# An attention step: the next rows normalised directly behind the join of the rotated parts

### Which function is being tuned?

```
h = h + attention(layernorm(h))        # 16 heads, rotary parts, causal softmax, then @ Wc
h = h + moe(layernorm(h))              # 8 experts, each takes its 512 best tokens
...
q = concat([q_c, rope(q_e)]);  k = concat([k_c, rope(k_e)])
scores = q @ k.T * scale;  att = softmax(where(causal, scores, -inf))
y = (att @ v) @ Wc
```

### What was edited?

In VectorE's part of a step, `norm1` is issued directly behind `join`, with the wait that precedes it in one step (for the reciprocal roots that GpSimd computes). `split_k` and `low_v` follow it. No instruction is added or taken away, and the other engines' code is the same.

```diff
                     add_attention(o)
                 if has_front:
                     join(n)
-                    split_k(n)
-                if has_v:
-                    low_v(at(b, 1), (r + 1) % 4)
                 if has_root:
                     ve.wait_ge(first_root, ROOT_OPS)
                 if has_next:
                     norm1(at(b, 3))
+                if has_front:
+                    split_k(n)
+                if has_v:
+                    low_v(at(b, 1), (r + 1) % 4)
                 if has_conv:
```

### What did one profiled run look like?

One profiled execution on the slowest core, in us unless ns is written; L12 is line 12 of the kernel. 1 busy time (PEld: TensorE's weight loads), 2 busy tenths in 40 slices (PEclk: granted clock), 3 DMA queues, 4 the chain that ended last, 5 costly groups with the idle time before them and its releaser, 6 DMA issues.

```text
span 443.0 us, 10750 instructions
## 1 busy us (share of the span) xinstructions
PE 390.9 (88%) x4061; PEld 251.1 (57%) x4067; DVE 326.7 (74%) x741; ACT 236.5 (53%) x365; POOL 211.1 (48%) x162
## 2 busy tenths in 40 slices
PE   5988498899889988667998889999999999999992
PEld 3434165666566666455443447575767676767572
DVE  1878958788878887767888777777777777757531
ACT  2634456766676667413300077575757575858530
POOL 3200633355435544419910455757585648472423
PEclk9999769999999999765899999999999999999998
DMA  8925523354324654000050171827273737372413
GB/s 275 337 59 134 164 49 73 62 101 68 71 59 96 73 73 62 13 26 1 0 197 2 49 240 50 226 62 223 59 217 66 201 87 211 74 191 60 47 13 36
DMA packets 55608, 45.48 MB, mean 103 GB/s; under 512 B 35121, under 2 KB 51506, under 8 KB 54962
## 3 DMA queue, kind: packets, MB, share of 16 engines
q1 hardware_dynamic: 49426, 36.44, 31.1%
q0 software_dynamic: 6144, 8.52, 10.6%
HBM read 28.11 MB, written 8.45 MB: 83 GB/s over the span
## 4 chain that ended last, share of the span: by engine, by line
PE 41%; issue 5%; POOL 4%; DVE 4%; DMA 3%; ACT 1%; POOLq 0%; ACTq 0%; DVEq 0%
PE ring L712 18%; PE ring L731 9%; PE qk_ps L731 5%; PE front L731 5%; POOL rows L1463 3%; DMA token_rows<-rows 2%; PE front L582 1%; DMA got<-token_rows,token_of 1%; PE v_ps L697 1%; POOL got L1415 1%; PE tail L697 1%; DVE xwin L1176 0%; DVE x2T L1009 0%; ACT x2T L1218 0%; POOLq L82 0%
## 5 line engine op out<-in xcount | busy, mean ns | idle before, releaser
L372 POOL TENSOR_TENSOR ph<-pT,ph 128x1024 f16<-128x1024 f32 x31 | 65.5, 2134 | 94.8 <-ACT ph L1218 94.8
L712 PE MATMUL ring<-qkT,wh 128*128 128x512 f16 x384 | 85.2, 379 | 1.0 <-DVE qkT L1171 1.0
L1422 POOL DMA_INDIRECT out<-parts,token_of x32 | 68.4, 2138 | 34.4 <-DVE parts L1187 30.2
L1415 POOL DMA_INDIRECT got<-token_rows,token_of x32 | 42.1, 1315 | 69.1 <-DVE token_of L1149 38.6
L1379 ACT ACTIVATE xwin<-ring,b1e 128x512 f16<-128x512 f32 x64 | 44.0, 687 | 54.9 <-PE ring L712 51.2
L1176 DVE TENSOR_TENSOR xwin<-pT,xwin 128x512 f16<-128x512 f32 x64 | 44.2, 691 | 36.6 <-ACT pT L1384 36.5
L712 PEld LDWEIGHTS ring<-qkT,wh 128*128 128x128 f16 x384 | 37.0, 98 | 43.3 <-DVE qkT L1171 1.1
L1384 ACT ACTIVATE pT<-ring,b1e 128x512 f32<-128x512 f32 x64 | 43.5, 680 | 0.0
L731 PE MATMUL ring<-wh,xwin 128*128 128x256 f16 x384 | 43.2, 273 | 0.0
L731 PEld LDWEIGHTS ring<-wh,xwin 128*128 128x128 f16 x384 | 37.6, 98 | 4.4
L834 DVE TENSOR_REDUCE front<-ring 128x8 f32<-128x1024 f32 x32 | 39.1, 1226 | 1.3 <-PE ring L519 0.4
(11 more groups left out here) (211 smaller groups left out, 772.5 us busy)
## 6 DMA issues: line engine op xcount, KB each, us to landing
stage<-in_w SPq DMA_DIRECT2D x16, 1024.0 KB, 7.5
stage<-in_wd SPq DMA_DIRECT2D x3, 1024.0 KB, 12.0
token_rows<-rows SPq DMA_DIRECT2D x1, 2112.0 KB, 9.3
out<-resid SPq DMA_DIRECT2D x16, 128.0 KB, 1.7
b<-in_b SPq DMA_DIRECT2D x1, 1024.0 KB, 20.8
later<-in_later SPq DMA_DIRECT2D x1, 777.0 KB, 17.6
xwin<-in_xwin SPq DMA_DIRECT2D x2, 384.0 KB, 9.5
early<-in_early SPq DMA_DIRECT2D x1, 644.0 KB, 14.4
```

The lines of the kernel that those rows point to most:

```text
L372: e.tensor_tensor(ph[:, 1, h, :], pT[:, h, :], ph[:, 0, h, :], ALU.subtract).then_inc(p_lo[half], 1)
L712: x = mm(o, W1[p][i][:, k, f * P:(f + 1) * P], gT[j][:, k, :], start=n == 0, stop=n == len(split_terms) - 1)
L1415: gp.indirect_dma_start(got[p][:, t, :], None, table, bass.IndirectOffsetOnAxis(ap=token_of[:, e, t:t + 1], axis=0)).then_inc(got_in[t], 16)
L1422: gp.indirect_dma_start(out_rows, bass.IndirectOffsetOnAxis(ap=token_of[:, e, t:t + 1], axis=0), contrib[:, t, :], None, compute_op=ALU.ad ...
```

### How fast was the old version?

| what | before |
|---|---|
| time, median of 3 runs | 442.56 us (441.95 to 442.85) |
| profiled execution: own time, span | 445.09 us, 443.0 us |
| TensorE matmul busy | 390.9 us (88%) |
| VectorE busy | 326.7 us (74%) |
| ScalarE busy | 236.5 us (53%) |
| GpSimd busy | 211.1 us (48%) |
| mean granted TensorE clock | 0.949 of full speed |

### What happened to the run time?

Run time went down by 1.2%.

The changed kernel takes 437.03 us (median of 4 runs, 435.48 to 438.41), against 442.25 us (4 runs, 441.18 to 442.85) of the kernel before: 5.2 us less, ratio 0.9879 with a 95% interval of 0.9838 to 0.9919. That is inside the predicted range and 0.2 us from the predicted 437.2 us. The profiled execution took 435.48 us with a span of 433.4 us, the shortest of its four runs. The profiled execution of the kernel before took 445.09 us with a span of 443.0 us, above all four of its other runs. So the 9.6 us between the two spans are more than the change is worth. The lengths of the steps repeat from execution to execution, and they say more than the spans.

The account below looks back on a forecast made before the run. TensorE, almost always busy and in fixed order, was taken to bound the steady attention step; 11 waits x 0.49 = 5.4 us off, from 442.56 to 437.2 us, range 435.9 to 439.6.

Parts of the forecast that it names:

- The wait and its place: TensorE ahead of the transposes, waiting for the normalised rows: goes in 11 steps, 0.49 us each, 5.4 us in all.
- the loop that sets the step: Values, division, row maximum, transposed scores, transposes, values; said to hold the wait, so the whole step should shorten.
- nothing new binds: No other engine takes the gain back: 0.5 us of VectorE's idle time ahead of the division is left afterwards.
- VectorE's idle 1.00 us: VectorE's idle time ahead of the division, waiting for TensorE; 0.5 us of it was to be left afterwards.
- keeps its distance: ScalarE follows the transposed scores and was to stay as far behind them as before; no size given.
- The splits: On VectorE, the splits of k and the low part of v were to start 0.3 to 0.4 us later.
- The fear of a lower granted clock: Denser steps could bring TensorE a 0.50 clock stretch, about 4 us lost; 16 us of it gives about 444 us.

### Why was the prediction right, and where it was not?

The main cause, as forecast: TensorE, which sets the length of the attention step, waited about 0.5 us in each of 11 steps for the normalised rows, and the earlier normalisation ended that wait. The time went from 442.25 to 437.03 us. Step lengths are read from the starts of VectorE's reciprocals, one per step. The 11 steps between the second and the thirteenth reciprocal, which hold ten of the eleven waits, took 96.88 us before and 92.91 us with the change (92.92 us in a second execution). With the new order kept and only the signal to TensorE sent from nearly its old place, 0.33 us of the 0.53 us wait were back, most steps were 8.71 us long against 8.89 us before, and the kernel took 441.28 us beside 442.11 us of the kernel before.

- The wait and its place. The forecast took 0.49 us per step off, 5.4 us in all, because the loop that sets the step "holds the wait". This held: a step is shortened by what the wait is shortened. In the changed kernel's first steady steps the length was 8.31 us, 0.58 us under the 8.89 us of before. That is a little more than the 0.53 us wait. From the start of the last mask matmul to the start of the transposes it was 0.94 us before (112.57 to 113.51 us), and 0.34 us (121.20 to 121.54 us) in the kernel with the new order and the cosine products in PSUM, where nothing held the transposes up.
- The step that failed: "nothing new binds". The forecast counted VectorE's idle 1.00 us as slack and never asked what runs beside the join, the addition of the two rotated products into q and k. The join reads both its inputs from SBUF. With the shorter step it begins while GpSimd's subtraction (of the high part of the exponentials) is running, and waits for it: it grew from 0.41 us over 0.83 and 1.07 us to 1.22 us. From the join hang ScalarE's high part of q, the two exponentials, their high parts, and from these GpSimd's next subtraction, which holds the next join. In the changed kernel GpSimd's subtractions began at 65.43, 73.99, 82.54 and 91.09 us, 8.55 us apart, while the steps were still 8.31 us long. So each join began some 0.24 us further inside the subtraction than the last, until this loop of 8.55 us took over from TensorE's. The 11 steps gave 4.0 us.
- What shows it: with the cosine products in PSUM, so that the join reads only one input from SBUF, it took 0.41 us though it began 0.40 us before GpSimd's subtraction ended. The 11 steps took 91.17 us, 5.7 us under before, and the time was 434.46 us beside 437.19 us of the changed kernel. The same edit on the kernel before changed nothing (441.91 us beside 442.11 us), so the blocking in the steady steps came with the change. Without it the steps give about what was forecast.
- The Trainium skill, page "SBUF — State Buffer", section "Who interferes with whom", says that a VectorE instruction with two SBUF inputs contends with a GpSimd instruction that reads SBUF, and one with at most one such input, outside of certain modes, does not. The traces agree: 1.22 us with two, 0.41 us with one. In the changed kernel's own trace an addition of the same size with one input in PSUM began at 111.14 us, in the middle of the subtraction (108.19 to 112.41 us), and took 0.41 us.
- ScalarE. The forecast said that it "keeps its distance" to the transposed scores. That was wrong for the same reason: its exponentials hang on the join, and began at 113.34 us for scores begun at 111.24 us, 2.10 us later, against 1.30 us before. That made TensorE's second half of the next scores wait for the exponential. The lines of the kernel before:

```profile
106.86 4.22 POOL L372 TENSOR_TENSOR ph<-pT,ph 128x1024 f16<-128x1024 f32 x2 [4.67 <-ACT ph L1218]
...
111.13 0.40 PE L547 MATMUL ring<-qkT 64*128 64x128 f16 x8 [0.37 <-ACT mT L1218]
...
112.43 2.10 ACT L1257 ACTIVATE pT<-ring,lift 128x1024 f32<-128x1024 f32 x2
```

- The splits. The forecast had the split of k and the low part of v start 0.3 to 0.4 us later. The split of k began 0.55 us behind the join's start before and 0.66 us behind it with the normalisation in between (both with a join of 0.41 us), only 0.11 us later. Instructions that follow each other there without a gap begin 0.33 us apart (low part of v and normalisation before, 112.72 and 113.05 us), so 0.22 us of the normalisation took the place of waiting.
- The total. It came out 0.2 us from the forecast although these steps gave only 4.0 us. What lies behind the 11 steps took 0.7 us more (276.2 against 275.5 us of the two spans), so by the medians some 1.9 us (5.2 - 4.0 + 0.7) would belong to what lies ahead of them. The first of the eleven waits is there, worth about half a microsecond. The rest is not shown to be the change's: the second reciprocal began at 64.27 us in one execution of the changed kernel and at 68.03 us in another, and the ratio's interval leaves 3.6 to 7.2 us for the whole. The closeness of the total is partly luck.
- The clock. The fear of a lower granted clock did not come true in the steady steps: it was 1.00 from 80 to 150 us with 66.29 us of TensorE work in those 70 us, against 62.98 us before. The stretch of low clock ahead of them comes and goes, and not with the change alone. It was granted 0.50 from 50 to 60 us before, and 0.66 from 55 to 65 us in the second execution of the changed kernel; the steps from the first to the second reciprocal took 10.30 and 10.76 us there. In the first execution of the changed kernel this step took 8.30 us at granted clock 1.00. So this one step holds 2.5 of the 3.8 us between the two executions' second reciprocals.
- The wait for the reciprocal roots. The move also put it ahead of the split of k in one early step, and VectorE then stood 1.85 us idle there in one execution and 3.91 us in another. The wait itself is not new: the old order with the cosine products in PSUM stood 2.94 us idle at it, behind the splits. The forecast left this out; its own price was not isolated.

### What carries over to other kernels?

When a wait on the bounding engine is removed, write down the next loop with its length before calling the gain: here the loop over the join, the exponentials and GpSimd was 0.34 us per step under the old length and 0.24 us above the new one. Two engines that just missed each other (GpSimd done at 106.86 + 4.22 = 111.08 us, 0.28 us before the join began) may meet once the step shortens. A blocked instruction is found by its duration, by comparing the same line of code in different steps, not in the table of waits. Moving one of two SBUF inputs to a PSUM region that is free at that time took the collision away at no cost in instructions.

### What did the hardware show that was not expected?

The same kind of stretch was already in the trace of the kernel before, in the first step. VectorE's low part of q, also with both inputs in SBUF, began 0.31 us after GpSimd's first subtraction and took 2.10 us, where it takes 0.42 us in the next step (timeline of the kernel before):

```profile
47.00 4.39 POOL L372 TENSOR_TENSOR ph<-pT,ph 128x1024 f16<-128x1024 f32 x2 [25.93 <-ACT ph L1218]
...
47.31 2.10 DVE L821 TENSOR_TENSOR parts<-qk,parts 128x256 f16<-128x256 f32 x1
...
57.27 0.42 DVE L821 TENSOR_TENSOR parts<-qk,parts 128x256 f16<-128x256 f32 x1
```

The next small operation, with 16 elements per partition, then took 2.09 us. Who comes first there differs from execution to execution, and between both stretched and neither lie 3.6 us of VectorE's time. In one execution of the changed kernel the low part of q was ahead of GpSimd, and only the small operation was stretched:

```profile
44.87 0.42 DVE L821 TENSOR_TENSOR parts<-qk,parts 128x256 f16<-128x256 f32 x1
...
45.22 2.09 DVE L991 SCALAR_TENSOR_TENSOR wr_parts<-later,wr_parts 128x16 f16<-128x16 f32 x1
```

In the other execution both were ahead of it:

```profile
46.16 0.42 DVE L821 TENSOR_TENSOR parts<-qk,parts 128x256 f16<-128x256 f32 x1
46.50 0.17 DVE L991 SCALAR_TENSOR_TENSOR wr_parts<-later,wr_parts 128x16 f16<-128x16 f32 x1
```

The cost does not follow the size of the stretched operation: 2.09 us against 0.17 us for the small one, and 2.10 us for the large one.

Less stretching there did not mean an earlier start of the steady steps. With both stretched (the kernel before, and the new order with the late signal) the second reciprocal began at 70.62 and 69.82 us. With only the small one stretched (the changed kernel, and the same with the cosine products in PSUM) it began at 64.27 and 65.00 us. With neither (the second execution of the changed kernel, and the kernel before with the cosine products in PSUM) it began at 68.03 and 67.47 us. In the first and the last pair the old and the new order are within 0.8 us of each other, so most of what differs ahead of the steady steps goes with the pattern of that execution. What causes it, no run here isolated.
